# A graph network's sum layers: 28 of 98 source tiles reused as weighed tiles in place of 42, in half tiles, and the weights picked ahead of the sums

## The chip, the cores and the metric

The kernel runs on one core of a Trainium2 chip. The metric is the device time of one execution in microseconds, the median of several runs. The engines are named as in the profile: PE (TensorE matmul), PEld (its weight loads), DVE (VectorE), ACT (ScalarE), POOL (GpSimd), SP (SyncE).

## The reference

12500 nodes with 64 features, 412500 directed edges sorted by destination. Five gathering layers follow each other, two that take a maximum over a node's edges and three that take a weighted sum. Cut to what matters:

```python
# layers 0 and 1 (maximum), the result goes through tanh between them
m = relu(x[src] @ W_pool + b_pool)
agg = segment_max(m, dst)
x = x @ W_self + agg @ W_neigh + bias
# layers 2, 3 and 4 (weighted sum); the weights are the same in all three
msg = x[src] * edge_weight
agg = segment_sum(msg, dst)
h = (agg + x) @ W1[i] + b1[i]
h = relu(batch_norm(h))
x = relu(h @ W2[i] + b2[i])
```

## The kernel before

The layers are called 0 to 4 here, `k` in the code; `MAX_PASSES` is 2, so layers 2 to 4 are the sum layers. The source nodes form 98 tiles (`hi`) of 128, two to a chunk (`c`, 49 chunks). The destinations form 7 blocks (the loop over `turn`) of 2 x 896 columns. For each block and chunk there is a dense matrix of zeros and ones in DRAM (`dense`, fp8, 448 KB), which says which source row a destination column takes; it is made in layer 0 from `codes` and read again later. Edges that don't fit this scheme go through lists: POOL gathers rows of `table` by indirect DMAs (L725), and DVE folds them (L1358), 104 steps a block, between its other work. In layers 2 to 4 a list's rows are also weighed first (L1340).

A sum layer has two kinds of tile.

A **normal tile** works so. PE multiplies the three bf16 parts of the features with the tile's columns of the dense matrix, 12 matmuls of 448 columns into one of two pairs of PSUM banks (`sum_parts`, L1806). PE then picks the edge weights with 4 matmuls into banks 4 and 5 (L1872). ACT copies these to `prod` (L956, `copy_weights`), DVE multiplies the sums with them (L1453, `weigh_tile`), and DVE adds the product of the tile before to a running sum (L1445, `add_tile`).

A **direct tile** uses that the weights are the same in three layers. In layer 2 PE picks its weights for every row with 8 matmuls (L1888, `weights_tile`), DVE multiplies them with the dense matrix in two halves (L1467, `make_tile`) and so makes the weighed matrix (fp32, 128 x 1792, 896 KB). ACT's queue stores it in `weighed_d` (L962, `keep_made`), and PE multiplies it with `node` in 4 fp32 matmuls that add up in banks 6 and 7 over the whole block (L1904, `direct_tile`); this is done one chunk later. In layers 3 and 4 SP loads the stored matrix again (L571), and PE does the 4 matmuls alone: neither ACT nor DVE has anything to do for such a tile but its list steps. The dense matrix of a direct chunk isn't loaded there.

Direct chunks are those with `c % 7` in 1, 3 and 5: 42 tiles of 98. Each engine works in the order of the code and waits on semaphores; nothing is reordered. SP issues all loads of a block in the order of the chunks: before each it waits until its place is free. There are 7 places for dense chunks, 3 for weighed tiles (`A_RING`) and 2 for weights (`w_ring`, each for 7 tiles, L560). At the end of a block DVE adds the two running sums (L1396) and the sums of banks 6 and 7 (L1402).

Of the kernel before, what the change touches and what calls it, by code (L numbers as in the profile page):

```python
# [6 lines left out]
N, D, E = 12500, 64, 412500  # L7
P = 128
# [38 lines left out]
BLOCKS = 7  # L47
# [14 lines left out]
DIRECT_AT = (1, 3, 5)  # L62
# [4 lines left out]
A_RING = 3  # L67
A_TILE = 2 * BLOCK
assert len(NORMAL_CHUNKS) % RING == 0 and D_TILES % A_RING == 0 and CHUNKS % PERIOD == 0 and PERIOD == RING
# [22 lines left out]
def build(nc, io):  # L92
# [4 lines left out]
    with ctx:  # L97
# [41 lines left out]
        weighed_t = [ring_f[:, A_AT + i * A_TILE:A_AT + (i + 1) * A_TILE] for i in range(A_RING)]  # L139
        block_sum = ring_f[:, A_AT + A_RING * A_TILE:A_AT + A_RING * A_TILE + BLOCK]  # L140
        assert A_AT + A_RING * A_TILE + BLOCK <= RING * CHUNK // 2
# [19 lines left out]
        small = agg_t[:, :, :].rearrange("p a n -> p (a n)")  # L161
        SMALL = NT + 1
# [185 lines left out]
        expanded = sem("expanded")  # L348
        dense_kept = [sem(f"dense_kept{s}") for s in range(RING)]
# [7 lines left out]
        half_made = sem("half_made")  # L357
        direct_ps = sem("direct_ps")
        made_kept = [sem(f"made_kept{s}") for s in range(A_RING)]
        made_in = [sem(f"made_in{s}") for s in range(A_RING)]  # L360
        block_added = sem("block_added")
        acc_kept = sem("acc_kept")
        acc_back = sem("acc_back")
# [120 lines left out]
        def _(sp):  # L484
# [51 lines left out]
            def stream_dense(k):  # L536
# [6 lines left out]
                if k == MAX_PASSES + 1:  # L543
                    for s in range(A_RING):
                        sp.wait_ge(made_kept[s], 16 * BLOCKS * (D_TILES // A_RING) + 16)
                before = k * BLOCKS * NT + BUMP


                def tiles_behind(turn, hi, last):
                    return turn * NT + (before + hi + 1 - (NT if hi > last else 0))  # L550

                with sp.Fori(0, BLOCKS) as turn:
                    tiles_at = sp.snap(turn * (NT * BLOCK))
                    tiles = codes[:, bass.ds(tiles_at, NT * BLOCK)].rearrange("r (h n) -> r h n", h=NT)
                    for c in range(CHUNKS):
                        if k >= MAX_PASSES and c % (W_TILES) in (0, 3):
                            wc = 2 * (c // W_TILES) + (c % W_TILES == 3)
                            sp.wait_ge(tile_ps, turn * NT + (before + W_TILES * (wc - 1)))
# [5 lines left out]
                        if k > MAX_PASSES and is_direct(c):  # L564
                            made_at = sp.snap(turn * (len(DIRECT_CHUNKS) * P) + DIRECT_CHUNKS.index(c) * P)
                            for u in range(CHUNK_TILES):
                                d = number(CHUNK_TILES * c + u)
                                c_before, u_before = divmod((d - A_RING) % D_TILES, CHUNK_TILES)
                                hi_before = CHUNK_TILES * DIRECT_CHUNKS[c_before] + u_before
# [10 lines left out]
                        else:  # L580
                            n = NORMAL_CHUNKS.index(c)
                            s = n % RING
                            c_before = NORMAL_CHUNKS[(n - RING) % len(NORMAL_CHUNKS)]
                            sp.wait_ge(tile_ps, tiles_behind(turn, CHUNK_TILES * c_before + 1, CHUNK_TILES * c))
                        sp.dma_start(ring_8[:, s, :], dense[bass.ds(rows_at, P), :]).then_inc(chunk_in[s], 16)
                if k >= MAX_PASSES:

                    sp.wait_ge(acc_kept, 16 * BLOCKS * (k - MAX_PASSES + 1))
                    sp.wait_ge(block_done, BLOCKS * (k + 1) + BUMP)
                    sp.wait_ge(table_in, 16 * NG * (k + 1))  # L590
                    sp.dma_start(node[:, :], acc_d).then_inc(acc_back, 16)
# [225 lines left out]
        def _(sc):  # L817
# [104 lines left out]
            def support_stream(k):  # L922
# [25 lines left out]
                def copy_weights(turn, hi):  # L948
                    m = number(hi)
                    sc.wait_ge(tile_ps, turn * NT + (k * BLOCKS * NT + hi + 1 + BUMP))  # L950
                    if m == 0:
                        sc.wait_ge(block_done, turn + (k * BLOCKS + BUMP))
                    if m >= 5:
                        sc.wait_ge(tile_added, turn * (N_TILES - 2) + ((k - MAX_PASSES) * BLOCKS * (N_TILES - 2) + m - 4 + BUMP))
# [3 lines left out]
                def keep_made(turn, hi):  # L958
                    d = number(hi)
                    c, u = divmod(hi, CHUNK_TILES)  # L960
                    sc.wait_ge(tile_done, turn * NT + (taken_before(k) + hi + 1))
# [1074 lines left out]
```

## Time and profile before

| What | Value |
|---|---|
| Median of 3 runs (range) | 10178.7 us (10128.64 to 10216.72) |
| The profiled execution's own time | 10108.43 us |
| Its span | 10106.6 us |
| Mean granted TensorE clock | 0.833 |
| DVE busy | 7355.4 us, 73% |
| PE busy | 6302.5 us, 62% |
| POOL busy | 5261.8 us, 52% |
| ACT busy | 2633.9 us, 26% |
| DMA, mean over the span | 217 GB/s |
| Chain that ended last, by engine | DMA 27%, PE 26%, DVE 18%, issue 15%, POOL 10% |

Busy shares are of the whole span. The three sum layers take about half of it, and they are read one by one below.

### The profile page before, as it was taken

The page shows a single profiled execution, that of the slowest core. Times are in us where ns is not written, and L with a number is a line of the kernel's source. Part 1 is how long each engine was busy: PE and PEld are TensorE (multiplying, and loading weights), DVE is VectorE, ACT ScalarE, POOL GpSimd, SP SyncE. Part 2 cuts the span into 40 slices and gives each one's busy share as a digit, 9 for nine tenths or more (in the row PEclk, how much of TensorE's full clock was granted, in tenths as well). Part 3 has the DMA queues.
Part 4 walks back from the last instruction along what each step waited for, and adds up shares of the span by engine and source line. Part 5 has one row for each costly group of instructions (what it writes and reads, how often), then busy time and mean ns, then how long its engine had stood idle before and what let it go on. Part 6 is the DMA issues. An engine that isn't in the chain of part 4 may idle for free.

```text
span 10106.6 us, 172295 instructions
## 1 busy us (share of the span) xinstructions
PE 6302.5 (62%) x52999; PEld 3434.6 (34%) x52999; DVE 7355.4 (73%) x15217; ACT 2633.9 (26%) x2883; POOL 5261.8 (52%) x5174
## 2 busy tenths in 40 slices
PE   0000441256665678887677777776787777778887
PEld 0000330133333345555333333334333334333334
DVE  7499992377777778888778777786676766666775
ACT  0000441266666620000211111112222223222222
POOL 2722777744444447774543444424565653565662
PEclk8555665688888889888899998998899998899998
DMA  4200222399999978886777777876999996999997
GB/s 139 56 21 2 20 20 56 123 295 305 314 304 303 320 213 208 198 198 169 236 239 244 245 239 241 252 237 202 279 288 288 287 273 227 262 264 290 298 296 213
DMA packets 844568, 2188.82 MB, mean 217 GB/s; under 512 B 315021, under 2 KB 328776, under 8 KB 842332
## 3 DMA queue, kind: packets, MB, share of 16 engines
q1 hardware_dynamic: 535209, 1445.09, 40.6%
q0 software_dynamic: 169648, 174.14, 18.1%
q10 hardware_dynamic: 138628, 556.47, 14.0%
q8 instruction: 518, 8.49, 0.3%
q14 instruction: 565, 4.63, 0.1%
HBM read 1573.96 MB, written 601.16 MB: 215 GB/s over the span
## 4 chain that ended last, share of the span: by engine, by line
DMA 27%; PE 26%; DVE 18%; issue 15%; POOL 10%; ACT 2%; DVEq 1%; SPq 1%; ACTq 0%; another core or an unknown queue 0%; POOLq 0%
PE psum L1806 11%; DMA ring<-codes 9%; PE psum L1904 9%; DMA ring<-weighed_d 8%; POOL weight_list L720 7%; DMA ring<-dense 6%; PE psum L1872 3%; DVE ring L1467 2%; DVE state L1358 2%; DMA weighed_d<-ring 2%; DVE ring L1383 2%; DVE scr L1445 2%; PE psum L1888 2%; POOL rows L725 1%; ACT ring L940 1%
## 5 line engine op out<-in xcount | busy, mean ns | idle before, releaser
L725 POOL DMA_INDIRECT rows<-table,idx_list x3640 | 3716.5, 1021 | 3404.2 <-DVE state L1358 2128.2
L1806 PE MATMUL psum<-ring,parts 128*64 128x448 fp8e4 x30576 | 3595.0, 381 | 1675.1 <-issue 769.6
L1806 PEld LDWEIGHTS psum<-ring,parts 128*64 128x64 bf16 x30576 | 2038.3, 117 | 3243.9 <-issue 2658.3
L1453 DVE TENSOR_TENSOR scr<-psum,scr 128x896 f32<-128x896 f32 x1176 | 1278.6, 1087 | 1153.1 <-ACT scr L956 1100.9
L956 ACT COPY scr<-psum 128x896 f32<-128x896 f32 x1176 | 1065.4, 906 | 3840.4 <-PE psum L1872 3637.5
L1424 DVE TENSOR_TENSOR scr<-psum,scr 128x896 f32<-128x896 f32 x1344 | 1455.8, 1083 | 497.5 <-DMA ring<-codes 368.0
L1904 PE MATMUL psum<-ring,node 128*64 128x448 f32 x7056 | 1513.5, 566 | 315.9 <-DMA ring<-weighed_d 315.2
L940 ACT CAST ring<-ring 128x1792 fp8e4<-128x1792 bf16 x686 | 1122.1, 1683 | 865.5 <-DVE ring L1383 862.9
L1358 DVE SCALAR_TENSOR_TENSOR state<-state,same_st,rows 128x64 f32<-128x64 f32 x3640 | 1024.7, 282 | 408.5 <-DMA rows<-table,idx_list 348.4
L1445 DVE TENSOR_TENSOR scr<-scr 128x896 f32<-128x896 f32 x1134 | 1233.4, 1088 | 0.0
L720 POOL DMA_INDIRECT weight_list<-ell_w_d,scr x728 | 717.7, 986 | 462.1 <-issue 244.7
L1904 PEld LDWEIGHTS psum<-ring,node 128*64 128x64 f32 x7056 | 544.8, 142 | 1042.0 <-issue 561.7
L1872 PE MATMUL psum<-w_ring,w_pick 128*64 128x448 bf16 x4704 | 706.7, 376 | 93.7 <-DVE ring L1467 56.4
L785 POOL DMA_INDIRECT feat<-list_sums,ends x490 | 484.8, 989 | 528.8 <-DMA list_sums<-state 381.0
L1467 DVE TENSOR_TENSOR ring<-psum,ring 128x896 f32<-128x896 f32 x588 | 613.6, 1085 | 146.2 <-PE psum L1888 69.4
L1888 PE MATMUL psum<-w_ring,w_pick 128*64 128x448 bf16 x2352 | 316.2, 394 | 353.9 <-DVE ring L1467 300.7
L1383 DVE TENSOR_SCALAR ring<-ring,lane 128x1792 bf16<-128x1792 bf16 x686 | 456.3, 706 | 2.9 <-DMA ring<-codes 2.7
L1872 PEld LDWEIGHTS psum<-w_ring,w_pick 128*64 128x64 bf16 x4704 | 272.8, 115 | 363.7 <-ACT scr L956 158.9
L1748 PE MATMUL psum<-ident,guard 128*1 128x128 f32 x2 | 0.6, 397 | 578.9 <-DVE guard L1248 578.9
L1308 DVE TENSOR_SCALAR node<-ring 128x128 bf16<-128x128 bf16 x2744 | 311.5, 223 | 47.7 <-ACT ring L859 47.7
L1888 PEld LDWEIGHTS psum<-w_ring,w_pick 128*64 128x64 bf16 x2352 | 132.0, 117 | 539.2 <-DVE ring L1467 365.7
L910 ACT COPY same_st<-same_list 128x26 f32 (+1 forms) x140 | 29.6, 213 | 1057.7 <-DVE state L1358 931.8
(211 smaller groups left out, 3516.2 us busy)
## 6 DMA issues: line engine op xcount, KB each, us to landing
ring<-weighed_d SPq DMA_DIRECT2D x588, 896.0 KB
ring<-dense SPq DMA_DIRECT2D x1078, 448.0 KB
ring<-codes SPq DMA_DIRECT2D x686, 448.0 KB
weighed_d<-ring ACTq DMA_DIRECT2D x294, 896.0 KB
dense<-ring ACTq DMA_DIRECT2D x343, 448.0 KB, 6.8
list_sums<-state ACTq DMA_DIRECT2D x280, 416.0 KB
rows<-table,idx_list POOLq DMA_INDIRECT x3640
w_ring<-codes SPq DMA_DIRECT2D x882, 24.5 KB
```

The lines of the kernel that those rows point to most:

```text
L720: pool.indirect_dma_start(out=weight_list[:, j:j + 1], out_offset=None, in_=ell_w_d, in_offset=bass.IndirectOffsetOnAxis(ap=w_idx[:, j:j + ...
L725: pool.indirect_dma_start(out=rows[:, s, i, :], out_offset=None, in_=table, in_offset=bass.IndirectOffsetOnAxis(ap=at, axis=0)).then_inc(g ...
L940: sc.copy(ring[:, s, h * n:(h + 1) * n], code_ring[:, (2 * c + h) % RING, :], saturate=False).then_inc(narrowed, 1)
L956: sc.copy(to.rearrange("p (h n) -> p h n", h=2), psum[:, 4:6, 0:HALF_BLOCK]).then_inc(w_copied, 1)
L1358: v.scalar_tensor_tensor(state[:, n, i, :], before, same_st[:, j:j + 1], rows[:, s, i, :], ALU.mult, op).then_inc(step_done, 1)
L1424: v.tensor_tensor(to, of, to, ALU.max).then_inc(tile_done, 1)
L1445: v.tensor_tensor(acc[m % 2], acc[m % 2], prod[m % 3], ALU.add).then_inc(tile_added, 1)
L1453: v.tensor_tensor(to, psum[:, at:at + 2, 0:HALF_BLOCK], to, ALU.mult).then_inc(tile_done, 1)
L1467: v.tensor_tensor(halves(weighed_t[d % A_RING][:, h * BLOCK:(h + 1) * BLOCK]), psum[:, at:at + 2, 0:HALF_BLOCK], halves(of), ALU.mult).the ...
L1806: last = pe.matmul(bank[at + half][h * D:(h + 1) * D, 0:HALF_BLOCK], part[:, hi * D:(hi + 1) * D], ring[:, s, from_col:from_col + HALF_BLO ...
L1872: last = pe.matmul(bank[4 + half][h * D:(h + 1) * D, 0:HALF_BLOCK], w_pick[:, pick, :], w_ring[:, wc % 2, from_col:from_col + HALF_BLOCK], ...
L1904: last = pe.matmul(bank[6 + half][h * D:(h + 1) * D, 0:HALF_BLOCK], node[:, hi * D:(hi + 1) * D], weighed_t[d % A_RING][:, from_col:from_c ...
```

## The change

Direct chunks are now those with `c % 7` in 2 and 5: 28 tiles of 98, and 70 tiles are normal. A weighed tile is handled in halves of 448 KB, each of 128 x 896, with seven places in place of three whole ones. A half now holds the columns of one `HALF_BLOCK` of both halves of the block, so that the picks, the product, the store, the load and the two matmuls of a half go one after the other with semaphores of their own (`w_ps`, `half_made`, `direct_ps`). In every normal tile PE now picks the weights first, signals `w_ps`, and then makes the sums; ACT's copy waits for `w_ps` alone. `block_sum` moves from the ring's memory to `agg_t`, which is free there, and some semaphores are merged. SP waits for a weighed half's place by `direct_ps` and for a dense chunk's place by the count of normal tiles.

```diff
-DIRECT_AT = (1, 3, 5)
+DIRECT_AT = (2, 5)
...
-A_RING = 3
+
+D_HALVES = 2 * D_TILES
+ADDS = N_TILES - 1
+A_RING = 7
...
@@ SP, layers 3 and 4
-                            for u in range(CHUNK_TILES):
-                                d = number(CHUNK_TILES * c + u)
...
-                                sp.wait_ge(tile_ps, tiles_behind(turn, hi_before, CHUNK_TILES * c + u))
-                                sp.dma_start(weighed_t[d % A_RING], weighed_d[u][bass.ds(made_at, P), :]).then_inc(made_in[d % A_RING], 16)
+                            for n in range(2 * CHUNK_TILES):
+                                u, half = divmod(n, 2)
+                                d = 2 * number(CHUNK_TILES * c) + n
+                                sp.wait_ge(direct_ps, turn * D_HALVES + ((k - MAX_PASSES) * BLOCKS * D_HALVES + d - A_RING + 1 + BUMP))
+                                sp.dma_start(weighed_t[d % A_RING],
+                                             weighed_d[u][bass.ds(made_at, P), half * BLOCK:(half + 1) * BLOCK]
+                                             ).then_inc(made_in[d % A_RING], 16)
...
@@ DVE, make_tile
+                    for half, at in enumerate((4, 2 * u)):
+                        d = 2 * number(hi) + half
+                        if half == 0:
+                            v.wait_ge(w_ps, turn * NT + (hi + 1 + BUMP))
+                        else:
+                            v.wait_ge(tile_ps, turn * NT + (k * BLOCKS * NT + hi + 1 + BUMP))
+                        v.wait_ge(direct_ps, turn * D_HALVES + (d - A_RING + 1 + BUMP))
...
@@ PE, normal_tile
-                    pe.wait_ge(parts_ready, NT * k + hi + 1)
-                    if u == 0:
...
-                    pe.wait_ge(tile_done, turn * per_block + (done + m - 1))
-                    pe.nop().then_inc(begun, 1)
-                    sum_parts(2 * u, hi, s)
                     weights_in(turn, hi, first)
                     weights_out(turn, hi)
...
-                    last.then_inc(tile_ps, 1)
+                    last.then_inc(w_ps, 1)
+                    pe.wait_ge(parts_ready, NT * k + hi + 1)
+                    if u == 0:
...
+                    pe.wait_ge(tile_done, turn * per_block + (done + m - 1))
+                    pe.nop().then_inc(begun, 1)
+                    sum_parts(2 * u, hi, s).then_inc(tile_ps, 1)
...
@@ PE, direct_tile
-                    d = number(hi)
...
+                    for half in range(2):
+                        d = 2 * number(hi) + half
...
+                        last.then_inc(direct_ps, 1)
```

The order on PE in layer 3, a normal tile and the direct tiles that follow it. Before:

```order
L1863 REGISTER_ALU [waits parts_ready]
L1806 MATMUL psum<-ring,parts 64x448 [waits tile_done]
L1806 MATMUL psum<-ring,parts 64x448 x11
L1853 REGISTER_ALU
L1872 MATMUL psum<-w_ring,w_pick 64x448 [waits w_copied]
L1872 MATMUL psum<-w_ring,w_pick 64x448 x3
L1904 MATMUL psum<-ring,node 64x448 [waits made_in2]
L1904 MATMUL psum<-ring,node 64x448 x3
L1899 REGISTER_ALU
L1904 MATMUL psum<-ring,node 64x448 [waits made_in0]
L1904 MATMUL psum<-ring,node 64x448 x3
```

And now:

```order
L1864 REGISTER_ALU
L1878 MATMUL psum<-w_ring,w_pick 64x448 [waits w_copied]
L1878 MATMUL psum<-w_ring,w_pick 64x448 x3
L1884 REGISTER_ALU [waits parts_ready]
L1817 MATMUL psum<-ring,parts 64x448 [waits tile_done]
L1817 MATMUL psum<-ring,parts 64x448 x11
L1916 MATMUL psum<-ring,node 64x448 [waits made_in4]
L1916 MATMUL psum<-ring,node 64x448
L1916 MATMUL psum<-ring,node 64x448 [waits made_in5]
L1916 MATMUL psum<-ring,node 64x448
L1916 MATMUL psum<-ring,node 64x448 [waits made_in6]
L1916 MATMUL psum<-ring,node 64x448
```

The picks (`w_ring,w_pick`) now stand ahead of the twelve sum matmuls (`ring,parts`), and each half of a weighed tile (`ring,node`) has two matmuls and a wait of its own.

The order on PE in layer 2, from the last direct tile's picks (waiting for `half_made` or `tile_done`) to the normal tile after it. Before:

```order
L1888 MATMUL psum<-w_ring,w_pick 64x448 [waits half_made]
L1888 MATMUL psum<-w_ring,w_pick 64x448 x3
L1883 REGISTER_ALU
L1888 MATMUL psum<-w_ring,w_pick 64x448 [waits tile_done]
L1888 MATMUL psum<-w_ring,w_pick 64x448 x3
L1863 REGISTER_ALU [waits chunk_in4,parts_ready]
L1806 MATMUL psum<-ring,parts 64x448 [waits tile_done]
L1806 MATMUL psum<-ring,parts 64x448 x11
L1850 REGISTER_ALU
L1872 MATMUL psum<-w_ring,w_pick 64x448 [waits half_made]
L1872 MATMUL psum<-w_ring,w_pick 64x448 x3
```

And now:

```order
L1899 MATMUL psum<-w_ring,w_pick 64x448 [waits tile_done]
L1899 MATMUL psum<-w_ring,w_pick 64x448 x3
L1861 REGISTER_ALU
L1878 MATMUL psum<-w_ring,w_pick 64x448 [waits half_made]
L1878 MATMUL psum<-w_ring,w_pick 64x448 x3
L1884 REGISTER_ALU [waits chunk_in3,parts_ready]
L1817 MATMUL psum<-ring,parts 64x448 [waits tile_done]
L1817 MATMUL psum<-ring,parts 64x448 x11
```

Before, the sums of the normal tile stood ahead of the picks that wait for `half_made` of the direct tile, the free banks 4 and 5; now they stand behind them.

The order on SP in layer 3, the loads of a direct chunk and of the dense chunk behind it. Before:

```order
L570 REGISTER_ALU
L571 ISA [waits tile_ps]
L571 DMA ring<-weighed_d 128x1792
L570 REGISTER_ALU
L571 DMA ring<-weighed_d 128x1792 [waits tile_ps]
L584 REGISTER_ALU
L585 ISA [waits tile_ps]
L585 DMA ring<-dense 128x3584
```

And now:

```order
L573 ISA [waits direct_ps]
L573 DMA ring<-weighed_d 128x896
L572 REGISTER_ALU
L573 ISA [waits direct_ps]
L573 DMA ring<-weighed_d 128x896
L572 REGISTER_ALU
L573 DMA ring<-weighed_d 128x896 [waits direct_ps]
L572 REGISTER_ALU
L573 DMA ring<-weighed_d 128x896 [waits direct_ps]
L587 REGISTER_ALU
L588 ISA [waits tile_ps]
L588 DMA ring<-dense 128x3584
```

Two loads of 128 x 1792 have become four of 128 x 896, each behind a wait for `direct_ps`, with the dense chunk still behind them in SP's order.

## Rows read from the trace of the kernel before

**Rows 1.** Windows, one for each sum layer: length, busy time (instructions), clock, DMA, GB/s.
```profile
4813.70:6847.30 2033.60, 1499.75 (x10976) 735.19 (x10976) 1617.23 (x2163) 365.26 (x453) 827.13 (x810) 0.91 0.77 241
6924.40:8435.00 1510.60, 1181.46 (x8624) 579.18 (x8624) 1037.76 (x1586) 370.19 (x464) 872.25 (x811) 0.91 0.92 279
8514.00:10026.30 1512.30, 1174.68 (x8624) 573.69 (x8624) 1037.64 (x1586) 370.35 (x464) 877.56 (x811) 0.91 0.92 279
```

**Rows 2.** Windows of the last six blocks of layers 2 and 3.
```profile
5113.00:6847.30 1734.30, 1280.98 (x9383) 628.37 (x9383) 1382.99 (x1848) 310.97 (x380) 681.41 (x667) 0.91 0.77 241
7162.70:8435.00 1272.30, 1009.14 (x7388) 494.93 (x7384) 880.11 (x1344) 309.87 (x380) 720.03 (x668) 0.92 0.92 282
```

**Rows 3.** Groups, layer 3, six blocks: busy, mean ns, idle before, releasers.
```profile
L1806 PE MATMUL psum<-ring,parts 128*64 128x448 fp8e4 x4028 | 477.6, 373 | 127.0 <-DMA ring<-dense 52.4 <-DVE scr L1453 43.2 <-issue 31.3
L1904 PE MATMUL psum<-ring,node 128*64 128x448 f32 x2016 | 446.3, 579 | 128.6 <-DMA ring<-weighed_d 127.9
L1453 DVE TENSOR_TENSOR scr<-psum,scr 128x896 f32<-128x896 f32 x336 | 365.0, 1086 | 378.0 <-ACT scr L956 345.9 <-PE psum L1904 27.3 <-issue 4.2
L1445 DVE TENSOR_TENSOR scr<-scr 128x896 f32<-128x896 f32 x324 | 352.5, 1088 | 0.0
L1358 DVE SCALAR_TENSOR_TENSOR state<-state,same_st,rows 128x64 f32<-128x64 f32 x624 | 175.3, 281 | 13.2 <-DVE rows L1340 1.9 <-DVE state L1358 1.0
```

**Rows 4.** Timeline, layer 3, steady stretch: start, length, engine, line.
```profile
7815.42 3.20 PE L1904 MATMUL psum<-ring,node 128*64 128x448 f32 x16
7818.43 1.33 PE L1806 MATMUL psum<-ring,parts 128*64 128x448 fp8e4 x12
7819.56 0.57 PE L1872 MATMUL psum<-w_ring,w_pick 128*64 128x448 bf16 x4
7820.17 0.91 ACT L956 COPY scr<-psum 128x896 f32<-128x896 f32 x1 [3.62 <-PE psum L1872]
7830.30 1.08 DVE L1453 TENSOR_TENSOR scr<-psum,scr 128x896 f32<-128x896 f32 x1
7832.49 1.08 DVE L1453 TENSOR_TENSOR scr<-psum,scr 128x896 f32<-128x896 f32 x1
```

**Rows 5.** DMA queues of layer 3, six blocks; q1 is SyncE's.
```profile
q1 hardware_dynamic: 65024, 311.39, 67.3%
q0 software_dynamic: 21408, 21.96, 20.0%
```

**Rows 6.** Windows in layer 3: two slow stretches and a quick one.
```profile
7680.00:7720.00 40.00, 17.16 (x88) 5.88 (x85) 11.30 (x18) 3.85 (x6) 26.18 (x28) 0.80 0.96 158
7740.00:7780.00 40.00, 35.96 (x288) 17.97 (x286) 34.51 (x55) 12.91 (x16) 28.48 (x26) 1.00 0.96 350
7894.00:7950.00 56.00, 34.68 (x214) 15.74 (x212) 24.30 (x39) 8.37 (x11) 27.29 (x27) 0.79 0.94 212
```

**Rows 7.** DMA queues in the slow stretch 7680:7720.
```profile
q0 software_dynamic: 656, 0.67, 53.4%
q1 hardware_dynamic: 1079, 5.21, 40.0%
```

**Rows 8.** DMA queues in the quick stretch 7740:7780.
```profile
q1 hardware_dynamic: 2639, 12.26, 84.1%
q0 software_dynamic: 828, 0.85, 6.6%
```

**Rows 9.** Groups, layer 2, six blocks.
```profile
L1467 DVE TENSOR_TENSOR ring<-psum,ring 128x896 f32<-128x896 f32 x504 | 525.9, 1085 | 123.8 <-PE psum L1888 59.5 <-DMA weighed_d<-ring 46.6 <-DMA ring<-dense 7.1
L1453 DVE TENSOR_TENSOR scr<-psum,scr 128x896 f32<-128x896 f32 x336 | 366.0, 1089 | 223.1 <-ACT scr L956 216.2 <-issue 6.6
```

**Rows 10.** Timeline of layer 2: the same matmul groups at the two clocks.
```profile
5711.53 2.45 PE L1806 MATMUL psum<-ring,parts 128*64 128x448 fp8e4 x12
5722.46 1.32 PE L1806 MATMUL psum<-ring,parts 128*64 128x448 fp8e4 x12
```

**Rows 11.** Window in layer 0, whose big loads are all 448 KB.
```profile
2250.00:2500.00 250.00, 153.72 (x1230) 83.00 (x1228) 189.16 (x312) 166.24 (x106) 117.83 (x124) 0.83 0.98 307
```

More of the change, by code:

```diff
@@ L544, in stream_dense, with tiles_before @@
                     for s in range(A_RING):
[L545 to L550, printed above, removed]
+                        sp.wait_ge(dense_kept[s], 16 * BLOCKS * (CHUNKS // RING + D_HALVES // A_RING) + 16)
+                before = taken_before(k)
+                per_block = taken_per_block(k)
+                def tiles_before(hi):
+                    return hi if k <= MAX_PASSES else sum(not is_direct(t // CHUNK_TILES) for t in range(max(0, hi)))
                 with sp.Fori(0, BLOCKS) as turn:
@@ L1880, in weights_tile @@
                     weights_out(turn, hi)
[L1881 to L1882 removed]
+                    for half, at in enumerate((4, 2 * (hi % CHUNK_TILES))):
+                        if half:
                             pe.wait_ge(tile_done, turn * per_block + (done + hi - 1))
[L1884 to L1889 removed]
@@ L1890, in weights_tile @@
-                    last.then_inc(tile_ps, 1)
-                def direct_tile(turn, hi):
-                    d = number(hi)
-                    if d == 0:
-                        pe.wait_ge(block_done, turn + (k * BLOCKS + BUMP))
-                    if k == MAX_PASSES:
-                        pe.wait_ge(tile_done, turn * per_block + (done + hi + 1))
-                    else:
-                        pe.wait_ge(made_in[d % A_RING], turn * (16 * (D_TILES // A_RING)) +
-                                   (16 * ((k - MAX_PASSES - 1) * BLOCKS * (D_TILES // A_RING) + d // A_RING + 1)))
-                    for half in range(2):
@@ L1902, in direct_tile @@
                         for h in range(2):
                             from_col = h * BLOCK + half * HALF_BLOCK
+                            for to in (0, D):
+                                last = pe.matmul(bank[at + h][to:to + D, 0:HALF_BLOCK], w_pick[:, pick, :],
+                                                 w_ring[:, wc % 2, from_col:from_col + HALF_BLOCK], start=True, stop=True)
+                        last.then_inc((w_ps, tile_ps)[half], 1)
+                def direct_tile(turn, hi):
+                    for half in range(2):
+                        d = 2 * number(hi) + half
+                        if d == 0:
+                            pe.wait_ge(block_done, turn + (k * BLOCKS + BUMP))
+                        if k > MAX_PASSES:
+                            pe.wait_ge(made_in[d % A_RING], turn * (16 * (D_HALVES // A_RING)) +
+                                       (16 * ((k - MAX_PASSES - 1) * BLOCKS * (D_HALVES // A_RING) + d // A_RING + 1)))
+                        elif half == 0:
+                            pe.wait_ge(half_made, turn * D_TILES + (number(hi) + 1 + BUMP))
+                        else:
+                            pe.wait_ge(tile_done, turn * per_block + (done + hi + 1))
+                        for h in range(2):
```

104 lines of the change are left out of this document (45 added, 59 removed).

## The prediction

> **What bounds the kernel now.** I read the windows by layer first. Only layers 2, 3 and 4 contain edited code: 2034, 1511 and 1512 us of the 10106.6 us span [rows 1]. Everything else I carry over unchanged. In these windows the reader should compare the five busy times and the DMA share with the length. In layer 2 DVE is busy for 80% and DMA for 77%. In layers 3 and 4 DVE is busy for 69% and PE for 78%, and DMA stands at 92%.
>
> A layer is seven equal blocks and a start, so the last six blocks give the time of one [rows 2]: 1734.3/6 = 289 us in layer 2 and 1272.3/6 = 212 us in layer 3. Layer 4 has nearly the same length and busy times as layer 3 [rows 1], and I treat it alike. Per block of layer 3 the resources hold: DMA 0.92 x 212 = 195 us, PE 1009.1/6 = 168 us, DVE 880.1/6 = 147 us, POOL 720.0/6 = 120 us. DMA is the fullest. The groups say the same from the other side: before its multiplication L1453 DVE idles 378.0 us in six blocks, 63 us a block, and PE idles 127.9 us for `weighed_d` loads and 52.4 us for `dense` loads [rows 3].
>
> The idle time of DVE has two sources. One is a slow stretch in each block. In 7680:7720 the DMA engines are as full as in 7740:7780 (0.96), yet 158 GB/s arrive in place of 350, and DVE works 11.3 us of 40 in place of 34.5; 7894:7950, one block later, looks alike [rows 6]. The queues show why: there POOL's gathers (q0) take 53.4% of the engines' time for 656 packets, while in the quick stretch 828 packets take 6.6% [rows 7, 8]. The list gathers are slow at that point of each block, and SP's loads get what is left, 5.21 MB in 40 us. The second source lies between slow stretches: PE needs as long for a direct tile as for a normal one, while DVE waits for the next normal one.
>
> **The change in layers 3 and 4.** Fourteen tiles a block become normal.
>
> DVE: each costs one multiplication and one addition. In the steady stretch two multiplications start 2.19 us apart, with one list step between [rows 4]; the list step is there for a direct tile too (about 0.2 us of it), so a tile adds 1.99 us, and 14 add 28 us. DVE goes from 147 to 175 us a block.
>
> PE: twelve sum matmuls take 1.13 us from their start to that of the picks, so four picks take about 0.38 us, 1.51 us together; two direct tiles take 3.20 us with the tail of the last matmul [rows 4]. That is 1.5 to 1.6 us for either kind, and PE stays at 168 us.
>
> DMA: q1 carries 311.39 MB in six blocks, 51.9 MB a block, in 67.3% of 212 us, 143 us [rows 5]. Removed are 14 loads of 896 KB, 12.8 MB; added are 7 dense chunks of 448 KB, 3.2 MB. What is left is 42.3 MB, which at the same rate is 116 us. All queues together go from 195 to 168 us.
>
> ACT's 14 more copies of 0.91 us [rows 4] and POOL lie beside that, since both have over 80 us to spare a block.
>
> So the fullest resource changes from DMA at 195 us to DVE at 175 us. How near can a block come to 175? The turn of the block leaves DVE idle for some 5 us (PE's last releases and the loop), as now; I keep it. The slow stretch is fixed in length by the gathers, 40 to 56 us [rows 6]; I take 50. At its rate q1 brings 6.5 MB in 50 us. A tile now costs 0.53 MB, and with the change 42.3/98 = 0.43 MB, so 15 tiles pass in place of 12. To them come the tiles already loaded when the stretch begins. SP waits at a direct chunk until the chunk before it is half consumed. With direct chunks two apart it is at most 4 tiles ahead; with three or four between them it is 6 to 8 ahead, and the loads have time to arrive, since DMA is no longer the fullest. I take 5 tiles. DVE at 175/98 = 1.79 us a tile could do 28 in 50 us, gets 20, and loses 8 x 1.8 = 14 us. Outside the stretch there remain PE at its lower clock after each pause (0.80 in the slow stretch, 1.00 in the quick one [rows 6]) and the restart behind it, for which I take 3 us. A block: 175 + 5 + 14 + 3 = 197 us, 15 less than now; over 14 blocks **-210 us**. The bounds: if the stretch is wholly covered, 183 us (-29 a block); if the lead doesn't grow and the second source of idle time stays, 210 (-2).
>
> **The order in a normal tile.** Before, the sums came first and ACT's copy followed the picks: behind two direct tiles DVE waited for 1.13 + 0.38 + 0.91 us and two hand-overs of 0.1 us, 2.6 us after PE was free. Now the copy runs beside the sums: 0.38 + 1.13 + 0.1 = 1.6 us [rows 4]. With two tiles of lead DVE still has nearly 5 us of work when a pair of direct tiles (3.2 us) begins, so pair and restart are just covered at the full clock. This is what takes most of the second source away, and it is contained in the 197 us. I book nothing more for it.
>
> **The change in layer 2.** DVE does two operations of 1.09 us for either kind of tile [rows 9], so its busy time stays. A direct tile costs PE 8 picks and then 4 fp32 matmuls, about 0.75 + 1.6 = 2.35 us; a normal one 1.51 us. PE loses 12 us of 214, but it is not the bound. What I expect to gain is DVE's wait for a place for the weighed tile: L1467 idles 46.6 us for stores in six blocks, 8 us a block [rows 9]. With a third fewer stores, seven half places and more chunks between, most of it goes: -7. DVE's idle time before L1467 for the picks, 59.5 us in six blocks, falls too, since a half can start after 4 picks and there are fewer: -4. Against that stands the new order. Behind a direct tile the picks wait for `half_made`, and before, the sums had already been made by then. Now 1.13 us of sums follow, where ACT's 0.91 us copy was before: +0.1 us in 14 places at the full clock, but at the lower clock, where the sums take 2.45 us in place of 1.32 [rows 10], about +1.4 us. The same holds behind a pair of direct tiles. The clock averages 0.91 [rows 2], that is the lower of its two levels (1.2 and 2.4 GHz) in 18% of the time: 28 places x (0.82 x 0.1 + 0.18 x 1.4) = +9, of which a third falls where DVE has other work: +3. Sum: -8 us a block, **-56 us** in the layer, with bounds of +20 and -25 a block.
>
> **Half tiles.** The new places hold 448 KB, and the loads become twice as many and half as large. In layer 0 the big loads are all of 448 KB, and DMA moves 307 GB/s at a share of 0.98 [rows 11]; with 896 KB loads in the mix it moves 350 [rows 6, 8]. From below the price is 0. From above, 25.7 MB a block at 307 in place of 350 GB/s is 84 - 73 = 10 us of DMA time a block, which still leaves DMA (178) near DVE (175). I take 0, because the packets of layer 0's window also share the engines with stores. The Trainium skill speaks against such a split: "DMA: Bandwidth & Descriptors", section Bandwidth, asks for transfers of at least 1 MiB and fits about 2.0 us of fixed cost to each. If nothing of that fixed cost overlapped, an estimate from that page is 56 more loads x 2 us = 112 us a block; the trace does not agree, since 448 KB loads queued behind each other in layer 0 keep the engines at 0.98.
>
> **The sum.** -210 - 56 = -266 us: 10108 becomes 9842, or 0.974. The profiled execution lies at the low end of the runs (10128.64 to 10216.72, median 10178.7), 0.7% under the median; the factor on the median gives **9910 us**.
>
> **The rivals.**
> 1. *The slow stretch is covered.* The rings are full when it begins, DVE never starves: 183 us a block, -29 x 14 = -406, and layer 2 gains 14 a block, -98. Together -504, or 0.950: 9670 us. For it: DMA then has 15 us a block to spare. Against it: SP's order lets it run only 6 to 8 tiles ahead, a quarter of 28.
> 2. *One bound for another.* DVE at 175 us, its waits at PE and the slow stretch add up to the old length: 210 us a block, -28, layer 2 unchanged. 0.997: 10150 us. For it: DVE, PE and DMA come to stand at 175, 168 and 168 us, and three such equal loads seldom overlap well; 80% of the new 210 would be DVE, about its share in layer 2 now. Against it: DVE ran at 34.5 of 40 us in the quick stretch even with DMA at 0.96.
> 3. *Slower: the sums behind the picks.* In layer 2 PE waits for DVE more often and falls to the lower clock; then each of the 28 places a block costs 1.4 us, 39 us a block, +275 in the layer, and layers 3 and 4 give 0: 1.027, 10450 us at full price. It decides once the loss outgrows the 210 us of the other layers, that is when the lower clock holds in over three quarters of the places; now it is 18%.
> 4. *Slower: the loads.* The 10 us of DMA time a block come on top, PE waits for halves one by one, and DMA stays the bound: 212 + 5, +70 us, 10250 us.
>
> **How the numbers follow.** The forecast (layer 3 blocks of 191 to 204 us) holds 0.55, rival 1 0.21, rival 2 0.15, rival 3 0.05, rival 4 0.04. A change of 1%, 102 us, is about what a measurement of this kernel can tell from none. Faster by over 1% are forecast and rival 1, with a small part of the forecast's upper edge lost and some of rival 2's lower edge gained: 0.77. Within 1%: 0.15. Slower: 0.08. The range reaches over rival 1 to 9670 us and up to rival 2 at 10150.
>
> **What would show it.** Right: blocks of layer 3 near 197 us, DVE busy about 175 us in each, DMA share under 0.90, the `weighed_d` wait of PE under 10 us a block, and ACT's copy no longer the releaser of L1453 but PE's sums. In layer 2 the wait of L1467 for stores nearly gone. Wrong: a DVE busy time that rises by other than 28 us a block, a slow stretch that grows or shrinks with SP's load (then the fixed 50 us fail), or a mean clock in layer 2 under 0.85.

## The result, and the profile after

The changed kernel takes 10131.1 us (median of 20 runs, 10051.5 to 10246.4) against 10179.2 us (20 runs, 10124.1 to 10276.9): a ratio of 0.9935, with a 95% interval of 0.9907 to 0.9963. The ratio compares only executions outside the slower state that some executions of either kernel fall into; the medians are over all 20. The interval leaves out 1, so the gain is real, but its 48 us are under the 1% that I named as the edge, and a fifth of the 266 us forecast. Its profiled execution took 10051.45 us with a span of 10049.6.

The windows of the changed kernel: layers 2, 3 and 4, then the last six blocks of layers 2 and 3. The columns are the window, its length, the busy time of PE, PEld, DVE, ACT and POOL with their instructions, the granted clock, the DMA share and GB/s.

```profile
4807.10:6871.10 2064.00, 1530.57 (x10976) 691.51 (x10976) 1608.33 (x2166) 454.36 (x554) 847.57 (x811) 0.82 0.65 194
6947.90:8421.20 1473.30, 1180.79 (x9408) 557.37 (x9408) 1215.85 (x1785) 460.16 (x564) 1022.50 (x812) 0.92 0.86 241
8497.50:9969.80 1472.30, 1188.78 (x9408) 562.47 (x9408) 1216.36 (x1785) 460.27 (x565) 1016.71 (x813) 0.91 0.86 241
5108.50:6871.10 1762.60, 1306.67 (x9402) 590.97 (x9396) 1375.04 (x1849) 385.89 (x464) 701.11 (x668) 0.82 0.65 194
7172.60:8421.20 1248.60, 1006.85 (x8060) 476.60 (x8060) 1032.42 (x1513) 385.73 (x464) 842.32 (x670) 0.93 0.86 243
```

Against [rows 1, 2], layer 2 lost 30 us, layers 3 and 4 gained 37 and 40. A block of layer 3 went from 212 to 208 us, not to 197. DVE's busy time rose by 25 us a block (147 to 172) and the DMA share fell from 0.92 to 0.86, both as forecast. Unexpected are POOL, 720 to 842 us in six blocks with the same number of instructions, and layer 2's clock, 0.91 to 0.82.

Groups of layer 2, last six blocks, which answer to [rows 9]: busy time, mean ns, idle before.

```profile
L1817 PE MATMUL psum<-ring,parts 128*64 128x448 fp8e4 x5038 | 672.9, 412 | 8.0 <-DVE scr L1459 6.1 <-DMA ring<-dense 1.1 <-issue 0.5
L1459 DVE TENSOR_TENSOR scr<-psum,scr 128x896 f32<-128x896 f32 x420 | 456.5, 1087 | 375.3 <-PE psum L1817 322.0 <-ACT scr L960 46.8 <-issue 6.1
L1479 DVE TENSOR_TENSOR ring<-psum,ring 128x896 f32<-128x896 f32 x336 | 349.9, 1082 | 7.7 <-issue 3.6
```

The making of weighed halves (now L1479) had idled 123.8 us, and now idles 7.7. But the multiplication (now L1459) idles 375.3 us in place of 223.1, and what it waits for is PE's sums. One wait went and another took its place.

Groups of layer 3, last six blocks, which answer to [rows 3].

```profile
L728 POOL DMA_INDIRECT rows<-table,idx_list x585 | 757.0, 1294 | 314.0 <-issue 171.9 <-DVE state L1367 141.7 <-DMA list_sums<-state 0.3
L1817 PE MATMUL psum<-ring,parts 128*64 128x448 fp8e4 x5040 | 579.4, 367 | 87.1 <-DMA ring<-dense 60.4 <-DVE scr L1459 23.9 <-issue 0.2
L1459 DVE TENSOR_TENSOR scr<-psum,scr 128x896 f32<-128x896 f32 x420 | 454.7, 1083 | 204.9 <-PE psum L1817 188.7 <-issue 16.2
L1916 PE MATMUL psum<-ring,node 128*64 128x448 f32 x1344 | 287.3, 563 | 78.4 <-DMA ring<-weighed_d 78.0
```

DVE's idle time before its multiplication falls from 378.0 to 204.9 us, 29 us a block less against 25 us more work: that is the gain of 4 us. The releaser is now PE's sums, as forecast. PE still waits 13 us a block for weighed tiles (21 before).

Where does it still idle? Two windows in one block of layer 3 of the changed kernel, the slow stretch and the quick one, and under them the slow stretch's two large queues (packets, MB, share of the engines).

```profile
7650.00:7725.00 75.00, 50.73 (x376) 23.72 (x370) 50.83 (x76) 18.33 (x22) 54.44 (x46) 0.86 0.98 181
7740.00:7780.00 40.00, 36.16 (x310) 17.34 (x308) 39.55 (x60) 14.93 (x19) 25.76 (x18) 1.00 0.86 299
```

```profile
q0 software_dynamic: 1526, 1.56, 50.9%
q1 hardware_dynamic: 3643, 11.12, 43.9%
```

Outside the stretch DVE works 39.55 of 40 us. In the stretch it idles for 24, and the stretch is 75 us long, not 50. The kernel before has the same stretch, one window of the same length in its layer 3:

```profile
7655.00:7730.00 75.00, 45.66 (x296) 21.21 (x296) 31.68 (x48) 12.50 (x16) 41.78 (x41) 0.83 0.94 197
```

Half of the gather queue's packets carry the data, 2048 bytes each; the other half have 4 bytes and take about 0.01 us. Counting the slices of 5 us in which the data packets take over 300 ns on average gives about 73 us a block before and 74 after. My windows of 40 and 56 us [rows 6] had each caught a part of it.

### The profile page after: what moved, and what is told of

The parts are those of the page before. It is cut to its first block, busy times and chain, and to the rows that moved or that the text cites. A ratio compares the mean times of both kernels' runs of the same rounds, so it can differ in the third digit from the quotient of the medians.

```text
span 10049.6 us, 178978 instructions
## 1 busy us (share of the span) xinstructions
PE 6352.6 (63%) x54567; PEld 3357.0 (33%) x54567; DVE 7699.8 (77%) x15607; ACT 2898.9 (29%) x3177; POOL 5560.0 (55%) x5174
## 4 chain that ended last, share of the span: by engine, by line
PE 24%; DVE 21%; DMA 20%; issue 19%; POOL 10%; ACT 3%; SPq 1%; DVEq 1%; ACTq 0%; POOLq 0%
PE psum L1817 12%; DMA ring<-codes 9%; POOL weight_list L723 7%; DMA ring<-dense 7%; PE psum L1916 5%; DVE scr L1451 5%; PE psum L1878 4%; DVE state L1367 3%; DVE ring L1479 2%; POOL rows L728 2%; DMA ring<-weighed_d 2%; DVE ring L1392 2%; ACT scr L960 2%; ACT ring L943 1%; DVE node L1248 1%
## 5 line engine op out<-in xcount | busy, mean ns | idle before, releaser
L728 POOL DMA_INDIRECT rows<-table,idx_list x3640 | 4009.7, 1102 | 3062.7 <-DVE state L1367 1773.5
L1817 PE MATMUL psum<-ring,parts 128*64 128x448 fp8e4 x34104 | 4043.9, 384 | 1444.1 <-issue 622.8
L1817 PEld LDWEIGHTS psum<-ring,parts 128*64 128x64 bf16 x34104 | 2204.8, 119 | 3088.9 <-issue 2306.7
L960 ACT COPY scr<-psum 128x896 f32<-128x896 f32 x1470 | 1330.9, 905 | 3509.3 <-PE psum L1878 2672.9
L1459 DVE TENSOR_TENSOR scr<-psum,scr 128x896 f32<-128x896 f32 x1470 | 1593.4, 1084 | 892.1 <-PE psum L1817 802.1
L1430 DVE TENSOR_TENSOR scr<-psum,scr 128x896 f32<-128x896 f32 x1344 | 1453.7, 1082 | 498.9 <-DMA ring<-codes 363.7
L1451 DVE TENSOR_TENSOR scr<-scr 128x896 f32<-128x896 f32 x1428 | 1548.8, 1085 | 0.0
L1916 PE MATMUL psum<-ring,node 128*64 128x448 f32 x4704 | 981.8, 555 | 163.5 <-DMA ring<-weighed_d 162.9
L1916 PEld LDWEIGHTS psum<-ring,node 128*64 128x64 f32 x4704 | 333.9, 139 | 650.5 <-issue 367.8
L1479 DVE TENSOR_TENSOR ring<-psum,ring 128x896 f32<-128x896 f32 x392 | 408.2, 1082 | 9.0 <-issue 4.3
L871 ACT CAST ring<-psum 128x392 bf16<-128x392 f32 x392 | 190.8, 487 | 332.1 <-PE psum L1787 325.8
```

Of the source, the lines that this page charges most:

```text
L728: pool.indirect_dma_start(out=rows[:, s, i, :], out_offset=None, in_=table, in_offset=bass.IndirectOffsetOnAxis(ap=at, axis=0)).then_inc(g ...
L960: sc.copy(to.rearrange("p (h n) -> p h n", h=2), psum[:, 4:6, 0:HALF_BLOCK]).then_inc(w_copied, 1)
L1430: v.tensor_tensor(to, of, to, ALU.max).then_inc(tile_done, 1)
L1451: v.tensor_tensor(acc[m % 2], acc[m % 2], prod[m % 3], ALU.add).then_inc(tile_added, 1)
L1459: v.tensor_tensor(to, psum[:, at:at + 2, 0:HALF_BLOCK], to, ALU.mult).then_inc(tile_done, 1)
L1817: last = pe.matmul(bank[at + half][h * D:(h + 1) * D, 0:HALF_BLOCK], part[:, hi * D:(hi + 1) * D], ring[:, s, from_col:from_col + HALF_BLO ...
```

## The experiments

All kernels change the new one, except one that changes the old. "Sums first" undoes the new order of a normal tile on PE; SP then waits for a weights place by `w_ps`, in layer 2 of the last two kernels for one tile more. "Spread" gives padding steps of the lists different table rows. The table has us from a layer's first matmul in its blocks to the last addition of the blocks, in the profiled execution; medians and ratios are of the whole kernel, with 95% intervals. A ratio is against executions of the kernel before taken beside that kernel (medians 10193, 10217 and 10243 us in three batches), so it isn't the quotient of two medians of the table. `spread_few_gathers` and `places4` have one execution each.

| Kernel | Layer 2 | Layer 3 | Layer 4 | Median us | Ratio to before |
|---|---|---|---|---|---|
| before | 2033 | 1510 | 1511 | 10179 | 1 |
| after | 2063 | 1472 | 1471 | 10131 | 0.9935 (0.9907 to 0.9963) |
| l2_sums_first | 2022 | 1472 | 1463 | 10097 | 0.9887 (0.9844 to 0.9929) |
| l34_sums_first | 2061 | 1524 | 1537 | 10254 | 1.0052 (1.0020 to 1.0084) |
| direct42 | 2060 | 1514 | 1518 | 10211 | 0.9999 (0.9966 to 1.0032) |
| places4 | 2062 | 1479 | 1462 | 10184, one run | not timed |
| spread_before | 1944 | 1241 | 1247 | 9205 | 0.9029 (0.8991 to 0.9067) |
| spread_after | 2058 | 1373 | 1362 | 9558 | 0.9387 (0.9342 to 0.9432) |
| spread_few_gathers | 2039 | 1274 | 1268 | 9361, one run | not timed |
| spread_direct42 | 1992 | 1228 | 1234 | 9241 | 0.9051 (0.8995 to 0.9106) |
| spread_direct42_l2 | 1892 | 1222 | 1227 | 9140 | 0.8952 (0.8904 to 0.8999) |
| spread_direct42_sums | 1895 | 1238 | 1239 | 9152 | 0.8919 (0.8841 to 0.8996) |

The set-up ahead of layer 0's end varies by some 140 us between profiled executions, with the same code (its first block ends at 2155 to 2296 us). The layer lengths (to the start of the last addition, so 1 us less than the windows above), which it doesn't touch, tell more than the medians where a few tens of us matter.

### The order in layer 2

```diff
-                    <picks, then sums>
+                    for step in ((sums, picks) if k == MAX_PASSES else (picks, sums)):
+                        step()
```

> The changed kernel with the order of before (sums, then picks) in the normal tiles of layer 2 alone. Theory O (the order behind the picks is what makes layer 2 longer): layer 2 falls from 2063 us to 2000 us or less, DVE's idle time before its multiplication in layer 2 falls from 375 us in six blocks to about 250, and the mean granted clock there rises from 0.82 to about 0.9. Rival F (fewer direct tiles make layer 2 longer, whatever the order, since PE has more pauses and a lower clock): layer 2 stays within 15 us of 2063. Layers 3 and 4 stay at 1472 us under both. Total: O 10131 - 60, F no change.

Measured, the window of six blocks of layer 2 and the multiplication's group:

```profile
5209.50:6936.80 1727.30, 1265.46 (x9383) 604.34 (x9383) 1371.76 (x1848) 386.29 (x464) 702.34 (x667) 0.86 0.66 198
```

```profile
L1459 DVE TENSOR_TENSOR scr<-psum,scr 128x896 f32<-128x896 f32 x420 | 456.8, 1088 | 342.8 <-ACT scr L960 337.3 <-PE psum L1817 5.5
```

Layer 2 falls by 41 us to 2022, 11 below the kernel before. So the order costs more than the whole loss. The clock comes back half way (0.82 to 0.86) and the idle time by 32 us of the 152. That is less than the theory had asked for (2000 us, a clock of 0.9, 250 us of idle time). Where the sums come first, DVE waits for ACT's copy again.

### The order in layers 3 and 4

```diff
-                    for step in ((sums, picks) if k == MAX_PASSES else (picks, sums)):
+                    for step in ((sums, picks) if k > MAX_PASSES else (picks, sums)):
```

> The changed kernel with the order of before (sums, then picks) in layers 3 and 4 alone. Theory H (picks first hides ACT's copy behind two direct tiles, about 1 us for each of 14 pairs a block): blocks of layer 3 go from 208 to about 218 us, the two layers together lose 120 us or more. Rival S (outside the slow stretch DVE is already at its bound and inside it the loads decide, so the order is worth little): less than 3 us a block, under 40 us in all. Layer 2 stays at 2063 us.

Layers 3 and 4 take 52 and 66 us more: 7.6 and 10 us a block in the last six. The multiplication's group in six blocks of its layer 3:

```profile
L1459 DVE TENSOR_TENSOR scr<-psum,scr 128x896 f32<-128x896 f32 x420 | 456.0, 1086 | 243.9 <-ACT scr L960 232.5 <-issue 11.1
```

DVE idles 39 us more than the 204.9 of the changed kernel, and waits for ACT's copy again. With 28 direct tiles the gain needs the new order; without it the layers are longer than before, 1524 and 1537 against 1510 and 1511.

### The padding steps

The lists of the 128 partitions have different lengths, and the steps behind a list's end all gathered row 0 of the table. The edit lets partition p take row 97(p+1). `before` gets the same two lines.

```diff
+                then(v.tensor_scalar(key_tile, key_flat, 0.5, float(NT - 1), ALU.is_lt, ALU.mult))
...
+                then(v.scalar_tensor_tensor(key_flat, key_tile, lane[:, :], key_flat, ALU.mult, ALU.add))
```

> The changed kernel with other rows for the padding steps of the lists: they all gathered row 0 of the table, now partition p gathers row 97(p+1); their results are used by nobody, the output is the same. Theory P (the slow stretch in each block is the padding steps' gathers of one and the same row): the stretch is gone, gather packets stay below 150 ns on average, blocks of layer 3 fall from 208 to 180 us, of layer 1 from 149 to about 135 us; the whole kernel falls by 500 us or more. Rival Q (the stretch comes from something else, for example from the stores of the lists or the gathers at a block's end): no block changes by more than 3 us.

> The kernel before with the same other rows for the padding steps. If theory P holds: blocks of layer 3 fall from 212 us to about 195, which is DMA's own share of a block (195 us less what the slow gathers took of it), so the kernel before stays behind the changed one by 10 us or more a block and the change is then worth 2 to 3% in all. Under Q nothing changes. If, with the stretch gone, the kernel before falls as far as the changed one, then DMA did not bound it outside the stretch.

Six blocks of layer 3 of `spread_after`, its gather queue, and two groups:

```profile
6870.00:8037.80 1167.80, 990.03 (x8060) 470.69 (x8060) 1030.84 (x1512) 385.71 (x464) 951.61 (x687) 0.95 0.78 260
```

```profile
q0 software_dynamic: 22048, 22.62, 8.0%
```

```profile
L728 POOL DMA_INDIRECT rows<-table,idx_list x603 | 834.1, 1383 | 183.8 <-issue 182.3 <-DVE state L1369 1.5
...
L1461 DVE TENSOR_TENSOR scr<-psum,scr 128x896 f32<-128x896 f32 x420 | 455.9, 1085 | 62.5 <-PE psum L1819 34.5 <-issue 17.5 <-ACT scr L960 10.2
```

And the same of `spread_before`:

```profile
6738.30:7785.50 1047.20, 940.06 (x7386) 479.61 (x7382) 879.90 (x1344) 310.16 (x380) 763.34 (x672) 0.98 0.94 342
```

```profile
q0 software_dynamic: 21590, 22.15, 7.1%
```

```profile
L725 POOL DMA_INDIRECT rows<-table,idx_list x587 | 663.9, 1131 | 209.6 <-issue 172.5 <-DVE state L1360 37.1
```

The slow stretch is gone in both: the same packets take 7 to 8% of the engines' time in place of 20% [rows 5]. It was the padding. Whether any one row that all share would do the same, or row 0 alone does, was not tested. But the two kernels change places. The old one falls to 175 us a block, the new one only to 195, and the old layout wins by 353 us. DVE needs 172 us a block in the new one, so something else ends last. POOL's gathers wait for nothing but their own issue: 951.6 us busy and 182.3 of issue are 1134 of 1168 us. Layer 1, where I had expected 135 us a block, kept 145 to 149 in all blocks but one, which fell to 131; that isn't settled.

### Is POOL the bound?

This kernel leaves out twelve of every thirteen list gathers in layers 2 to 4, so the list part of its sums is wrong; it serves to time the rest.

```diff
+                if k >= MAX_PASSES and i:
+                    return
...
-                    in_offset=bass.IndirectOffsetOnAxis(ap=at, axis=0)).then_inc(gathered[k][s], 16)
+                    in_offset=bass.IndirectOffsetOnAxis(ap=at, axis=0)).then_inc(gathered[k][s], 16 * (SLOT_STEPS if k >= MAX_PASSES else 1))
```

> The changed kernel with spread padding, and of the 13 list gathers of a slot only the first is made in layers 2 to 4 (it counts for all 13); the other 12 rows are left over from before, so the list part of the sums isn't computed. Theory G (with the slow stretch gone, POOL is the bound of layers 3 and 4 of the changed kernel: its gathers take 1383 ns each and it idles only for issue): blocks of layer 3 fall from 195 to about 180 us, DVE's 172 and its pause at a block's turn. Rival D (DVE and PE limit each other, POOL only keeps pace): no block changes by more than 3 us. Layer 2, where POOL has time to spare, stays at 2058 us.

```profile
6850.60:7934.50 1083.90, 964.89 (x8060) 461.94 (x8056) 1027.69 (x1512) 386.14 (x464) 190.15 (x129) 0.98 0.77 263
```

The block falls from 195 to 181 us and DVE is busy for 95% of it. The DMA share is the same as with all gathers (0.77 and 0.78), so it isn't their traffic that was in the way: POOL was the bound. Layer 2, expected to stay at 2058 us, fell to 2039; no run shows why.

Why do its gathers take 1383 ns? In layer 3 they took 1090 ns before and 1294 after, for the same work. The timeline of the changed kernel, layer 3:

```profile
7616.31 1.08 DVE L1451 TENSOR_TENSOR scr<-scr 128x896 f32<-128x896 f32 x1
...
7616.91 1.30 POOL L728 DMA_INDIRECT rows<-table,idx_list  x1 [0.30 <-issue]
...
7620.70 1.08 DVE L1451 TENSOR_TENSOR scr<-scr 128x896 f32<-128x896 f32 x1
7620.71 1.89 POOL L728 DMA_INDIRECT rows<-table,idx_list  x1 [0.31 <-issue]
...
7624.41 1.08 DVE L1459 TENSOR_TENSOR scr<-psum,scr 128x896 f32<-128x896 f32 x1
...
7625.10 0.94 POOL L728 DMA_INDIRECT rows<-table,idx_list  x1 [0.30 <-issue]
```

A gather that starts beside DVE's addition (both inputs in SBUF) ends 0.82 us after the addition ends: 7617.39 + 0.82 = 7618.21, and 7621.78 + 0.82 = 7622.60. One that starts beside the multiplication, which reads PSUM, takes 0.94 us, although an addition begins 0.31 us into it. The additions themselves stay at 1083 ns. Over six blocks of layer 3, 204 of 583 gathers start inside an addition before, with a mean of 1.33 us, and 291 of 584 after, with a mean of 1.61; one that starts beside the multiplication or beside an idle DVE takes 0.94 us in both. That makes up nearly all of the rise from 1090 to 1294 ns. Every direct tile that becomes normal adds an addition, and the gathers pay for it. The Trainium skill, "SBUF — State Buffer", section "SBUF: two separate sides", states that a DVE operation with two SBUF inputs and a GpSimd operation that reads SBUF take an exclusive lock on a port pair, and that the other waits for the whole instruction. The trace agrees where the addition comes first, with 1.89 us against 0.94. It doesn't where the gather comes first: the addition that starts 0.31 us into a gather is not held up, and that gather still takes 0.94 us. With less than 0.2 us between them some gathers wait all the same (22 in these six blocks, with a mean of 1.38 us).

### The count of direct tiles alone

```diff
-DIRECT_AT = (2, 5)
+DIRECT_AT = (1, 3, 5)
```

> The changed kernel with the direct chunks of before (c % 7 in 1, 3, 5: 42 tiles), still in halves with seven places and with the picks first. It splits the change in two: the count, and all the rest. Theory C (the smaller count is what gains in layers 3 and 4, since SP has 9.6 MB a block less to load): blocks of layer 3 go back to 210 us or more, from 208. Rival N (the count gains nothing, because DVE's 28 more us a block take back what the loads give; the new order and the places gain): blocks of layer 3 at 200 us or less. In both layer 2 keeps its longer length, 2060 us, if the order of picks and sums makes it.

Six blocks of its layer 3:

```profile
7256.20:8535.30 1279.10, 1019.07 (x7388) 467.42 (x7388) 878.82 (x1345) 310.49 (x380) 748.53 (x669) 0.89 0.95 282
```

213 us a block against 208 with 28 tiles and 212 before. So the fewer direct tiles give 5 us a block in layer 3, and halves, places and order together give nothing at 42. Layer 2 stays at 2060: under the slow stretch the count isn't what makes it longer. POOL's 748.5 us are 28 above the 720.0 of before with as many additions, so of the 20 us a block that POOL gained in the changed kernel, 5 come without the fewer direct tiles.

> Both edits: spread padding, and 42 direct tiles in halves with seven places, picks first. If the count of 28 costs more than it gives once the slow stretch is gone (DVE's additions hold up POOL's gathers), this falls under the 9558 us of the changed kernel with spread padding, to about 9200, level with the kernel before with spread padding, or under it if the picks first help (blocks of layer 3 under 174 us). If it stays above 9400, the halves and the order cost the rest, in layer 2 above all.

With the padding spread and 42 direct tiles, layers 3 and 4 are 145 and 128 us shorter than with 28. The count that helps by 5 us a block under the slow stretch costs 20 without it. Without the stretch it costs in layer 2 too: 2058 us with 28, 1992 with 42.

> As spread_direct42, but in layer 2 with the sums ahead of the picks in a normal tile. If the order is what lengthens layer 2, it is shorter here than in spread_direct42 by 40 us or more, and the whole is 9150 us or less, the fastest of all. If not, the two agree within 15 us in layer 2.

Layer 2 of `spread_direct42_l2` and, in the second row, layer 3, six blocks each; then layer 2 of `spread_direct42`; then the multiplication's group in layer 2, of either in the same order:

```profile
4811.50:6425.70 1614.20, 1244.57 (x9383) 619.53 (x9383) 1371.25 (x1849) 310.98 (x380) 687.57 (x667) 0.92 0.73 260
6689.60:7725.60 1036.00, 955.62 (x7376) 459.73 (x7376) 878.16 (x1345) 309.73 (x380) 800.70 (x686) 0.97 0.97 349
```

```profile
4853.10:6556.30 1703.20, 1266.49 (x9392) 567.49 (x9392) 1373.39 (x1849) 311.10 (x380) 677.05 (x667) 0.90 0.69 246
```

```profile
L1461 DVE TENSOR_TENSOR scr<-psum,scr 128x896 f32<-128x896 f32 x336 | 365.1, 1087 | 223.1 <-ACT scr L960 222.3 <-issue 0.5
```

```profile
L1461 DVE TENSOR_TENSOR scr<-psum,scr 128x896 f32<-128x896 f32 x336 | 365.1, 1087 | 265.3 <-PE psum L1819 228.2 <-ACT scr L960 37.2
```

The order alone takes 100 us off layer 2, over twice what it took with 28 tiles and padded gathers. DVE's idle time before its multiplication falls by 42 us; the making of the halves idles 15.4 us in place of 60.0. This is the fastest kernel here together with the next, 0.895 of the time before; layer 3 now has DMA at a share of 0.97.

> As spread_direct42_l2, but with the sums ahead of the picks in layers 3 and 4 too. In the changed kernel that order cost 52 and 66 us in the two layers. If it is the copy behind two direct tiles that DVE waits for, 42 direct tiles have more such places (21 pairs a block against 14) and the loss is at least as large: blocks of layer 3 at 177 us or more, the whole above 9190 us. If DMA, at a share over 0.9, is the bound there now, the order changes under 2 us a block.

Sums first in layers 3 and 4 as well costs 2.6 and 1.7 us a block there, between the two expectations; over the whole kernel the two can't be told apart. This kernel has the count and the order of `spread_before`, so the two show what the halves, their places and the new semaphores give alone: 3 and 8 us in layers 3 and 4 (1238 and 1239 against 1241 and 1247), and 49 us in layer 2 (1895 against 1944).

### The places

```diff
-A_RING = 7
+A_RING = 4
```

> The changed kernel with four places for weighed halves in place of seven, that is two tiles' worth. Theory L (how far SP's loads run ahead matters in layers 3 and 4, because it carries DVE into the slow stretch): blocks of layer 3 grow from 208 us to 213 or more. Rival W (SP is held by the places for the weights and by the slow stretch itself, not by these): under 2 us a block. In layer 2 the half places free themselves early enough either way: at 2063 us, within 10.

Layer 3 is 7 us longer and layer 4 is 10 shorter: four places do as well as seven. What holds SP is mostly something else. Its waits in six blocks of layer 3 of the changed kernel:

```profile
SPq L563 <- PE psum L1817: 365.0, 77, 11.9
SPq L573 <- PE psum L1916: 216.4, 72, 7.8
```

L563 is the wait for a place in `w_ring`, which has two: SP passes the load of the weights of tiles 14 to 20 only when tiles 0 to 6 are done. At such a point it is some 7 tiles ahead at most, whatever `A_RING` is. With four places SP waits about as long, only elsewhere: 172.7 us at L563 and 434.6 at the weighed places, in a window of 1250 us. With one execution such differences say nothing.

## Why the prediction was wrong

**The end of it.** The sign and the mechanism in layers 3 and 4 were right, the sum was not: -210 forecast, -77 measured by the windows; -56 forecast for layer 2, +30 measured.

**The step that failed most in layers 3 and 4 is the length of the slow stretch, "40 to 56 us [rows 6]; I take 50".** It is 73 us. The lead was mis-sized beside it ("I take 5 tiles"). Counting the multiplications and the direct tiles' matmuls between 60 and 135 us of each block of layers 3 and 4, 29 tiles pass on average, while q1 brings enough for 26 or 27. So the lead gave 2 tiles and not 5. DVE could do 42 in 75 us, so it loses 13 x 1.8 = 23 us, and with the 3 of the restart 26; measured is 27 us of idle time between 55 and 150 us of a block. The prediction had 14 + 3. That is 10 of the 11 us between 197 and 208. Outside of the stretch DVE's idle time before its multiplication fell from 21 us a block to 7, and 5.2 of these are the turn of the block, as forecast; 2 us more lie before its other operations. DVE's own work was 3 us less than forecast. A block is then 172 + 27 + 7 + 2 = 208 us. That is near rival 2's 210, but not by its mechanism: outside of the stretch PE, DVE and DMA do overlap well, at 39.55 of 40 us. That the whole kernel's 10131 us lie close to rival 2's 10150 is luck, since rival 2 left layer 2 unchanged.

**The step that failed in layer 2 is the clock and the order: "+9, of which a third falls where DVE has other work".** The waits for stores and picks went, 19 us a block where 11 were forecast; what the halves and places give layer 2 by themselves is 7 us a block where the padding is spread (1895 against 1944 us). But DVE's wait for PE's sums took their place, 25 us a block more, and the mean granted clock fell from 0.91 to 0.82. Of the two levels, the lower one (1.2 GHz) then holds in 36% of the time in place of 18%, and the sums behind the picks take 2.45 us there [rows 10]. This is rival 3's mechanism at a part of its full price of 275 us: putting the sums first again gives back 41. The prediction had named a clock under 0.85 as what would show it wrong. Why the clock falls with this order stays open: PE is busy for 74% of the six blocks in both kernels.

**That "ACT's 14 more copies of 0.91 us [rows 4] and POOL lie beside that" failed for POOL, though it shows only without the stretch.** I had taken POOL's time as independent of DVE. It rose by 20 us a block (120 to 140), some 15 of them by the fourteen more additions. Under the slow stretch this cost nothing that shows, and at 195 us a block it is the bound.

**SP's lead was put down to the wrong cause.** I derived 6 to 8 tiles from the weighed places alone and took 5. The two weights places, which I had overlooked, hold SP back longer in the changed kernel (365 us against 216). Before, it was the other way round (574.4 us at the weighed places L571, 199.0 at the weights L560). Seven half places in place of four buy nothing.

**What held.** DVE +28 us a block (+25 measured). DMA share under 0.90 (0.86). Half tiles at no price: with the same count and order, `spread_direct42_sums` loads 448 KB at a time and takes 1238 us in layer 3, and `spread_before` takes 1241 with loads of 896 KB. The estimate against it counted "56 more loads"; 56 is all the half loads of a block, which are 28 more than whole tiles would need and 14 more than before. The 2.0 us for each, taken from the Trainium skill ("DMA: Bandwidth & Descriptors"), are fitted there, in the section "Anatomy of one DMA — SWDGE (gpsimd) path", to DMAs issued from GpSimd; these loads are SP's. The wait of PE for weighed tiles fell, but to 13 us a block and not under 10. The first blocks of layers 3 and 4, which I had treated like the others, gave 12 and 14 us each, a third of the gain.

**Rival 1** ("the slow stretch is covered") was thought a matter of the rings. They decide little (`places4`); the stretch itself could be removed, and that takes a tenth off the kernel before.

## What to carry to other kernels

Measure the length of a disturbed stretch over a whole period before putting it into a sum; its cause may be cheaper to remove than to cover. Look at which rows an indirect gather really takes, its padding above all, before trading the load of DMA for that of DVE. When work moves to DVE, look at whether its inputs both lie in SBUF and what GpSimd does meanwhile.

## What the runs showed of the hardware that I had not expected

- **Gathers of one row.** Where padding steps asked for row 0 in all partitions that had them, gathers took 50.9% of the 16 engines' time for 1526 packets in 75 us, that is 0.509 x 16 x 75 / 1526 = 0.40 us a packet. With the rows spread it is 0.080 x 16 x 1167.8 / 22048 = 0.07 us. Half of these packets carry 4 bytes and take next to nothing, so a data packet takes about twice as long, 0.8 against 0.14 us. All queues together brought 181 GB/s in the stretch. With the rows spread, layer 0's blocks too fell from about 240 to 200 us.
- **A gather's issue on GpSimd waits for DVE's addition.** 0.94 us alone, up to 1.89 where it starts inside one; means of 1090, 1294 and 1383 ns as more gathers do (204, 291 and 350 in six blocks). Where the gather starts over 0.2 us ahead of the addition, neither waits.
- **A profit that turns with its surroundings.** 28 in place of 42 direct tiles: -5 us a block with the slow stretch, +20 without it.
